# Self attention: the copy of an attention tile from PSUM moved two steps later, and the projection's wait for it split

**Profiler page.** How to read it: one execution, slowest core, us unless ns; L and a number is a source line. 1 busy time by engine, 2 the same in 40 slices (tenths; PEclk the granted TensorE clock), 3 DMA queues, 4 the chain that set the end, 5 groups by cost and what they waited for, 6 DMA issues and landing times. The chain is left out here.

```text
span 2683.0 us, 45364 instructions
## 1 busy us (share of the span) xinstructions
PE 2471.5 (92%) x13712; PEld 1839.2 (69%) x13712; DVE 1569.3 (58%) x4076; ACT 1257.4 (47%) x2712; POOL 1000.7 (37%) x1234
## 2 busy tenths in 40 slices
PE   7789999768999999999998689999699999999997
PEld 4367677556676767767675467776478888888886
DVE  3168787557667666666775387876455424442442
ACT  1155554338787777868777355554231111111110
POOL 0024444426666566666665334444301101110111
PEclk9889999979999999999999899999899999999999
DMA  9511221243233332423323212212232001100100
GB/s 277 149 65 58 80 76 53 79 133 100 65 92 82 91 102 59 109 66 98 89 71 79 68 59 85 83 64 86 82 115 71 20 31 51 51 20 31 51 35 16
DMA packets 129474, 207.42 MB, mean 77 GB/s; under 512 B 39902, under 2 KB 40671, under 8 KB 129263
## 3 DMA queue, kind: packets, MB, share of 16 engines
q1 hardware_dynamic: 119023, 171.36, 22.1%
q0 software_dynamic: 10240, 33.56, 3.3%
HBM read 115.87 MB, written 38.65 MB: 58 GB/s over the span
## 5 line engine op out<-in xcount | busy, mean ns | idle before, releaser
L1391 DVE CUSTOM_DVE_ANT_0 s_scores<-s_ps_score,s_mask_add 128x512 f32<-128x512 f32 x512 | 333.4, 685 | 264.7 <-PE s_ps_score L1472 259.5
L1276 POOL TENSOR_SCALAR s_probs<-s_probs,s_inv 128x512 f32<-128x512 f32 x512 | 349.8, 697 | 262.0 <-DVE s_inv L1398 261.2
L1318 ACT ACTIVATE s_probs<-s_scores,s_low_score 128x512 f32<-128x512 f32 x512 | 366.8, 721 | 91.3 <-DVE s_low_score L1391 69.7
L1327 ACT COPY s_probs_t<-s_ps_turn 128x512 f32<-128x512 f32 x512 | 272.0, 583 | 127.5 <-PE s_ps_turn L1482 127.3
L1653 ACT ACTIVATE m_hid<-m_ps_hid,m_b 128x512 f32<-128x512 f32 x128 | 88.3, 690 | 515.3 <-PE m_ps_hid L104 477.9
L798 POOL TENSOR_TENSOR x_probs<-x_probs,x_inv 128x308 f32<-128x308 f32 x256 | 195.1, 765 | 321.4 <-DVE x_inv L906 319.7
L1482 PEld LDWEIGHTS s_ps_turn<-ident,s_probs 128*128 128x128 f32 x2048 | 231.5, 141 | 106.9 <-POOL s_probs L1276 50.7
L1482 PE MATMUL s_ps_turn<-ident,s_probs 128*128 128x128 f32 x2048 | 271.9, 276 | 26.3 <-ACT s_probs_t L1327 23.5
L850 ACT ACTIVATE x_probs<-x_scores 128x308 f32<-128x308 f32 x256 | 118.0, 461 | 328.5 <-DVE x_scores L916 328.3
L1681 DVE CAST m_hh<-m_hid 128x512 fp32r<-128x512 f32 x128 | 54.3, 424 | 361.1 <-ACT m_hid L1653 361.1
L1625 POOL TENSOR_TENSOR m_res<-m_res,m_gated 128x512 f32<-128x512 f32 x32 | 41.5, 1297 | 480.3 <-DVE m_gated L1694 479.7
(11 more groups left out here) (165 smaller groups left out, 5349.7 us busy)
## 6 DMA issues: line engine op xcount, KB each, us to landing
s_stack<-s_high_part SPq DMA_DIRECT2D x512, 64.0 KB, 2.0
x_after_cross<-x_res POOLq DMA_DIRECT2D x64, 256.0 KB, 2.3
norm_x<-x_after_cross SPq DMA_DIRECT2D x16, 1024.0 KB, 8.0
s_stack<-s_with_cos SPq DMA_DIRECT2D x256, 64.0 KB, 2.0
p_w<-L_xcond_adaLN_W SPq DMA_DIRECT2D x9, 1024.0 KB, 14.6
norm_x<-x SPq DMA_DIRECT2D x8, 1024.0 KB, 5.3
x_res<-x SPq DMA_DIRECT2D x8, 1024.0 KB, 5.3
s_res<-x_after_cross SPq DMA_DIRECT2D x8, 1024.0 KB, 6.7
```

The lines of the kernel that those rows point to most:

```text
L1276: pool.tensor_scalar(tile, tile, inv[:, n % PR:n % PR + 1], 0.0, ALU.mult, ALU.add).then_inc(probs_done.sem, 1)
L1318: act.activation(probs[:, n % PR, :], scores[:, n % 2, :], ACT.Exp, bias=low_score[:, n % PR:n % PR + 1], scale=-1.0, accum_out=sums[:, n ...
L1327: act.copy(probs_t[:, r, 2 * i:2 * i + 2, :], turn_ps[i][:, :].rearrange("p (c n) -> p c n", c=2)).then_inc(turned_out.sem, 1)
L1391: dve.tensor_tensor_reduce(scores[:, n % 2, :], score_ps[n % 2][:, :], mask_add[:, 2 * half + n % 2, :], 1.0, BIG, ALU.add, ALU.min, low_s ...
```

**Old kernel.**

- time, median of 3: 2,688.08 us (2,686.12 to 2,689.4)
- the profiled execution: time, span: 2,684.64 us, 2,683.0 us
- mean granted TensorE clock, share of full: 0.971
- TensorE matmuls busy: 2,471.5 us (92%)
- VectorE busy: 1,569.3 us (58%)
- ScalarE busy: 1,257.4 us (47%)
- GpSimd busy: 1,000.7 us (37%)
- 620 to 970 us: TensorE, ScalarE busy of 350 us: 336.33, 270.71
- the 64 copies into `s_att`, ns: least, median, most: 369, 392, 399
- first and last start of these copies: 612.4, 1,491.8 us

**Task.**

```python
x_norm = _ln(x, norm1_w) * (1 + sc_msa) + sh_msa
q1, k1, v1 = qkv(x_norm[:, :n])      # n = 256, qkv applies the rotary embedding to q and k
q2, k2, v2 = qkv(x_norm[:, n:])
...
s = jnp.einsum('bqhd,bkhd->bhqk', q, k) * scale
s = jnp.where(mask, s, jnp.finfo(s.dtype).min)
a = jax.nn.softmax(s, axis=-1)
self_out = jnp.einsum('bhqk,bkhd->bqhd', a, v).reshape(b, s, d) @ attn_out_W
x = x + g_msa * self_out
```

**Patch.**

`att_out` of a slot is emitted two steps later: for slot k at step 4k + 10 in place of 4k + 8, in both cases ahead of the exponentials of that step. The copies of slots 6 and 7 of a batch thus lie in steps 2 and 6 of the next batch, where they lay in steps 0 and 4. `attend` stays at step 4k + 7. The projection, whose block 0 begins in step 4 and block 2 in step 8, waited at block 0 for all eight copies of its batch; it now waits at block 0 for seven and at block 2 for the eighth. At the end of the last batch the order is as it was.

```diff
 ATT_LAG = LAG + HG
+ATT_OUT_LAG = ATT_LAG + HG - 1
...
-                    if n % HG == 0 and n >= ATT_LAG + 1:
-                        att_out(b, (n - ATT_LAG - 1) // HG, par)
-                    elif n % HG == 0 and before:
-                        att_out(b - 1, (n - ATT_LAG - 1 + HS) // HG, 1 - par)
+                    if n % HG == ATT_OUT_LAG % HG and n >= ATT_OUT_LAG:
+                        att_out(b, (n - ATT_OUT_LAG) // HG, par)
+                    elif n % HG == ATT_OUT_LAG % HG and before:
+                        att_out(b - 1, (n - ATT_OUT_LAG + HS) // HG, 1 - par)
                     head(b, n)
...
                 if half == 0:
                     if t == 0:
                         pe.wait_ge(wo_in, 16)
+                        pe.wait_ge(att_out.sem, att_out.at(b, 2 * NG - 1))
+                    if t == TT // 2:
                         pe.wait_ge(att_out.sem, att_out.at(b, 2 * NG))
                     pe.wait_ge(gated_done.sem, gated_done.at(b, t))
```

**After the run.** Change in run time: +0.19%.

| | before | after |
|---|---|---|
| time, median of 22 runs each | 2,685.05 us (2,676.38 to 2,689.4) | 2,688.56 us (2,682.8 to 2,697.31) |
| ratio to before, 95% interval | | 1.0019 [1.0012, 1.0027] |
| span of the profiled execution | 2,683.0 us | 2,689.3 us |
| mean granted TensorE clock in it | 0.971 | 0.966 |
| TensorE, ScalarE busy | 2,471.5, 1,257.4 us | 2,475.9, 1,256.0 us |

The changed kernel is slower by 0.19%, about 5 us by the ratio (3.2 to 7.3 us) and 3.5 us by the medians. The time lies in the range that was given, but the interval of the ratio lies wholly above 1, and no effect was forecast.

The account below looks back on a forecast made before the run. TensorE was taken to bound the self attention, so ScalarE delays count only as TensorE idle time. The terms, -0.26 + 0.26 us a batch, sum to 0 over 8 batches: 2,687.5 us, range 2,682 to 2,694.

Parts of the forecast that it names:

- the cost at step 26: New place at step 26: the exponential follows without idle time, the attention waits 0.34 us for ScalarE; +0.26 us a batch.
- the gain at step 16: Old place at step 16, not free: transposes behind wait 0.33 us for probabilities; moving that copy saves up to 0.26 us.
- The sum of the prediction: Self attention: -0.26 + 0.26 = 0 us a batch, over 8 batches 0 us.
- the last batch taken like the others: Self attention: the sum of 0 us a batch was applied to all 8 batches, with no separate last batch.
- these places in the other batches: New places other than step 26: slack, at steps 14 and 22 about 0.29 us, at 18 and 30 ahead of the attention.
- the projection's wait: Projection: relaxing it brings nothing; its matmuls wait only for the gate product, 0.4 us, none for the attention tile.
- the old place in step 8: Old places after the turned tiles: mostly free, only step 16 named as not free; step 8 not listed.
- almost as full as TensorE: Self attention, about 605 to 1,510 us: TensorE busy nearly throughout, ScalarE almost as full.
- The strongest opposite case: New places at steps 14, 26, 30 each cost 0.39 us in 8 batches: 9.4 us, 2,697 us; slower by over 0.2%: 0.13.

**Why the prediction was right in one half and wrong in the other.**

**The main cause.** A batch has 32 steps, and after every four of them TensorE makes an attention tile, a slot, which ScalarE copies out. One of the eight copies of a batch, that of slot 4, moved from step 24, where ScalarE had idle time, to step 26, where it has none and where TensorE waits for ScalarE next. The copy takes 0.26 us of ScalarE's time there, and each batch gets longer by that. With this copy alone moved, each of the first seven batches got 0.24 to 0.28 us longer and the ratio to the kernel before was 1.0013 [1.0004, 1.0022]; with all others moved and this one left, -0.04 to 0.00 us and 1.0003 [0.9991, 1.0015]. That is 1.8 us in seven batches. In the last batch, where TensorE waited 1.23 us for ScalarE at the attentions of steps 19, 23 and 31 already, four copies cost 0.26 to 0.27 us each, about 1.1 us. Together the schedule explains 2.9 us of a measured 3.5 us (medians) to 5 us (ratio).

**Right: the cost at step 26.** The prediction named this place and this size, 0.26 us, from two rows of the trace: an exponential that follows without idle time, and an attention that waits 0.34 us for ScalarE. After the change it waits 0.61 us. The test by doubling agrees: with slot 4 alone moved and copied twice in step 26 each batch was 0.55 to 0.60 us longer, while a second copy in step 24 of the kernel before changed nothing (0.00 to 0.02 us either way), since the exponential there waits for the row minimum in any case.

**Wrong: the gain at step 16.** The sum set against this cost a gain of 0.26 us: taking the copy out of step 16 would let the exponentials start sooner, and the transposes behind them waited 0.33 us for probabilities. The exponentials and the transposes did come sooner. TensorE, before:

```profile
987.35 0.50 PE L104 MATMUL s_ps_dense<-s_wh,s_xh 128*128 128x512 f32 x1 [0.24 <-DVE s_xl L1367]
```

and after, where the same instant reads 1.36 us earlier:

```profile
983.95 1.06 PE L1483 MATMUL s_ps_turn<-ident,s_probs 128*128 128x128 f32 x8
984.77 0.71 PE L1473 MATMUL s_ps_score<-s_stack 96*128 96x512 f32 x2
985.99 0.50 PE L104 MATMUL s_ps_dense<-s_wh,s_xh 128*128 128x512 f32 x1 [0.51 <-DVE s_xl L1368]
```

The transposes stood at 985.57 before; 983.95 + 1.36 = 985.31, so they are 0.26 us early and their wait is gone. The `dense_part` matmuls behind them wait 0.51 us for VectorE's split of the input, in place of 0.24, and start at 985.99 + 1.36 = 987.35, exactly where they were. The whole gain was turned into a longer wait for the next engine. VectorE had no gap there. Its timeline before:

```profile
985.16 0.69 DVE L1391 CUSTOM_DVE_ANT_0 s_scores<-s_ps_score,s_mask_add 128x512 f32<-128x512 f32 x1
985.77 1.52 DVE L1367 TENSOR_TENSOR s_xl<-norm_x,s_xh 128x512 fp32r<-128x512 f32 x2
987.22 0.21 DVE L1398 RECIPROCAL s_inv<-s_sums 128x1 f32<-128x1 f32 x2
```

and after:

```profile
984.41 1.52 DVE L1368 TENSOR_TENSOR s_xl<-norm_x,s_xh 128x512 fp32r<-128x512 f32 x2
```

984.41 + 1.36 = 985.77: ScalarE's earlier casts did not move VectorE at all. On ScalarE itself the 0.26 us were spent by the same copy two steps on:

```profile
985.61 1.05 ACT L1328 COPY s_probs_t<-s_ps_turn 128x512 f32<-128x512 f32 x2
986.55 0.38 ACT L1334 COPY s_att<-s_ps_att 128x256 f32<-128x256 f32 x1
986.81 0.74 ACT L1319 ACTIVATE s_probs<-s_scores,s_low_score 128x512 f32<-128x512 f32 x1
```

So the step that failed is the term of -0.26 us, which was 0.00: it read one wait of TensorE and not the next one behind it. The sum of the prediction, 0 us a batch, should have been +0.26 us in the first seven batches, and with the last batch, below, about 2.9 us in all.

**Wrong: the last batch taken like the others.** The prediction multiplied one batch by eight, with slack for the copies at their new places in steps 18, 22 and 30. In the last batch these had none: against a run with the old order in the last batch alone, the exponentials fell back by 0.26 or 0.27 us at each of steps 18, 22, 26 and 30, and the wait of the attention of step 19 was 1.50 us in place of 1.23 us. This adds 0.8 us that the prediction put at nothing.

**Right: these places in the other batches, and the projection's wait.** In the first seven batches the copies moved to steps 14, 18, 22 and 30 cost nothing that lasts, as read, and the projection's relaxed wait brought nothing: from 700 to 1,490 us its matmuls waited 0.4 us for the gate product before and after, and never for an attention tile. Three smaller readings were off without a lasting effect: the old place in step 8 was not free either (the exponential followed the copy by 0.25 us), the new places in steps 2 and 10, which the prediction did not name, made those steps 0.26 us late, and ScalarE was not almost as full as TensorE (270.71 against 336.33 of 350 us). The strongest opposite case, 9.4 us from 0.39 us at each of steps 14, 26 and 30 in every batch, did not occur: in the first seven batches only step 26 cost, and 0.26 us.

**What stays open.** The measured effect is 1.0019 [1.0012, 1.0027], 3.2 to 7.3 us, and 1.0020 [1.0007, 1.0033] when measured again; the schedule gives 2.9 us. A rest of 0.3 to 4.4 us is not explained. With the last batch alone in the old order the ratio was 1.0011 [1.0000, 1.0023], too wide to show the 1.1 us in the time itself. Runs of one kernel differ by over 10 us, and the mean granted clock goes with it: the changed kernel took 2,690.95 to 2,697.31 us at 0.966 and 2,682.8 to 2,685.2 us at 0.972. A difference in this mean is not the whole effect: at a mean of 0.970 the median was 2,688.03 us in 11 runs of the changed kernel and 2,683.71 us in 7 of the kernel before. In the 100 us behind the self attention, from 1,500 to 1,600 us, the clock was lower in each of the five profiles with the copy in step 26 (0.81 to 0.90) than in the three without (0.91 to 0.93). Whether the change makes the low clock likelier there was not shown.

**How a copy of 0.39 us costs 0.26.** The next instruction of ScalarE starts 0.26 us after the start of the copy, while the copy still has 0.12 us to run (it starts at 1012.57 and takes 0.38, and the next one starts at 1012.83). The Trainium skill, "ScalarE: Activation LUTs", section "What ACT_TABLE_LOAD costs", gives an overlap of about 93 ns for back-to-back activations; the trace shows somewhat more behind these copies, 0.11 to 0.13 us, and the measurement decides. The prediction used the traced 0.26 us, and this held.

**What to carry to other kernels.**

Ahead of moving an instruction, list for its old and its new place the idle time right behind it on its own engine: where there is some, the instruction is free, and where there is none and the engine that bounds the kernel waits for this one, it costs the time by which it delays the next one, in every round. A gain at the old place counts only if every wait of the bounding engine up to the next place of the moved instruction would shrink, so read the next wait too: here it belonged to a third engine that was busy without a gap. Read the last round of a loop by itself: without the next round's work beside it, places that had slack had none. In a periodic kernel, compare the starts of one instruction round by round; that showed 0.26 us in 113, where runs of the whole differ by over 10 us.

**What the runs showed of the hardware that was not expected.**

Short idle times at the loop's branch were followed by the lower clock in some executions and not in others. TensorE's first scores behind the two branches back of the loop waited 1.9 to 2.3 us for nothing that the profile shows. From 910 to 920 us, around the first, the granted clock was 0.87 in the kernel before, 0.83 in the changed kernel and 1.00 in the second execution of it, which gained 1.6 us there on the kernel before; from 1,140 to 1,150 us, around the second, it was 1.00, 1.00 and 0.83, and that execution lost 2.0 us. The same code thus gained or lost several times what the change costs a batch.
